# A graph-attention kernel on one core: one short column, its rows moved by SyncE, and three node chunks ahead of the edges

## The chip, the core and the metric

The kernel runs on one core of a Trainium2 chip. The metric is device time in microseconds (us) of one execution. Engines are named TensorE (PE), VectorE (DVE), ScalarE (ACT), GpSimd (POOL) and SyncE (SP). SP computes nothing here, it only issues DMAs; ACT issues DMAs beside its computing; POOL issues the indirect DMAs, which take 128 row numbers from a column of indices and move 128 rows of 32 floats.

## The reference

There are N = 100,000 nodes with 32 features and E = 25,000 edges (src, dst, a 2x32 attribute), sorted by dst. With heads H = 2 and F = 32:

```
h   = relu(layernorm(x))
fs  = (h @ W2s + b2s).reshape(N, 2, 32);  fd = (h @ W2d + b2d).reshape(N, 2, 32)
en, ev = fs[src], fd[dst]
e   = sum(leaky_relu(en + ev, 0.2) * attn, axis=-1)
alpha = softmax of e over the edges with the same dst
msg = softmax(en * edge_attr * alpha, axis=-1)
g   = segment_sum(msg, dst, N).sum(heads)
out = x + (h + g) @ W1 + b1
```

## The kernel before

**Nodes.** All rows of x go through layernorm, relu and the product with W1 in M = 13 chunks (`CHUNKS`, 12 of four units and one of two, a unit being 16 rows on each of 125 partitions). A chunk is loaded (`move`, L490), normalised on DVE (`node_norm`, L1155 to L1166) with squares and roots on ACT, transposed and multiplied on PE, added to x on DVE (`node_adds`, L1174) and stored from ACT's queue (L492). `MBEFORE` chunks come ahead of the first edge group, then chunk `MBEFORE + g` shares the loop with edge group g.

**Edges.** The edges lie on EP = 128 partitions in C = 196 columns, edge after edge along a partition's row, in two blocks: 64 columns (block 0) and CB = 132 (block 1). 25,000 edges leave 88 pads; before, they are the last 88 columns of the last partition (`LASTROW`, `PADS`). Each edge needs two rows of x, one for src and one for dst, in `ends`. POOL gathers a column of 128 rows with one indirect DMA (`gather`, L568). The src rows of the last `SINGLE` = 8 columns are instead fetched one by one by SP (L539, 1,024 DMAs of 128 bytes, their addresses read from `single_idx`, 32 at a time).

The columns form NG = 13 edge groups: groups 0 to 10 of 16 columns, group 11 of 12 (columns 176 to 187) and group 12 of 8 (188 to 195). An edge group begins on DVE with a reduction over its gathered rows (`edge_norm`, L1199), which waits for all of the group's gathers, and group 12 for SP's single rows too. `softmax(0)` comes ahead of group 4, `softmax(1)` after group 12. Then `third(t)` computes messages and runs of sums: the 8 thirds of block 0 (8 columns each) ride along with edge groups 4 to 11, the 11 thirds of block 1 (12 columns each) come after `softmax(1)`, the first one beginning at column 64. Each third ends with one or two additions at L1375, of up to 8 columns, which raise `s_row` and leave finished output rows in `base`.

**Stores of edge rows.** A finished row replaces the node's row in `out`, so all node chunks have to be stored first (`s_store`). Rows that are not the last of a run have the address NOWHERE and are skipped. Columns 0 to 5 (`STORED` = 6) are stored row by row by SP (L553, 768 DMAs), columns 6 to 8 by ACT (L791, 384 DMAs, a few at a time between the thirds), columns 9 to 195 by POOL, one indirect DMA a column (`store_rows`, L634), in order, each after its addition at L1375. `fix_rows` holds the rows that were closed across partitions, two more indirect DMAs, one after block 0 and one at the very end.

**Order on the queues.** POOL: 8 early gathers, a wait for a flag that says whether the edges are unsorted (they are not, so a large branch is jumped over), all other gathers, a wait for `s_store`, all stores. SP: loads, 1,024 single fetches, then this:

```python
            sp.wait_ge(s_row, 1)
            sp.wait_ge(s_row_idx, 16)
            for b in range(XB):
                sp.wait_ge(s_store[b], 32 * len(range(b, M, XB)))
```

and the 768 stores. ACT stores the last node chunk at the top of edge group M - MBEFORE: in the loop over groups stands `if m == M: node_store(m - 1)` with `m = MBEFORE + g`. The addresses of the row-by-row stores come back from memory (`s_row_idx`) after the last chunk's relu.

The flag's chain is: `dst_ext` loaded by SP (six DMAs), a comparison and a sum on DVE (L1022, L1024), a product on PE, the flag on DVE (L1026).

Of the kernel before, what the change touches and what calls it, by code (L numbers as in the profile page):

```python
# [5 lines left out]
def gnn_kernel(nc, x, src, dst, edge_attr, W1, b1, W2s, b2s, W2d, b2d, attn, out):  # L6
# [14 lines left out]

    EP = 128
# [7 lines left out]
    LASTROW = E - EDGE0[1] - (EP - 1) * CB  # L30
    PADS = CB - LASTROW
# [3 lines left out]
    SINGLE = 8  # L35
# [10 lines left out]
    assert C % G == 0 and CA % G == 0 and 0 < LASTROW <= CB and EARLY <= G  # L46
# [64 lines left out]
    MBEFORE = 2  # L111
# [10 lines left out]
    r_e = edge_attr.rearrange("e h f -> e (h f)")  # L122

    ctx = ExitStack()
    with ctx:
# [45 lines left out]

        single_idx = sb("single_idx", [1, EP * SINGLE], i32)

        src_far = sb("src_far", [EP, SINGLE], i32)
        scat_far = sb("scat_far", [EP, POOL0], i32)
# [30 lines left out]
        store_idx = sqm[0:1].rearrange("p n f -> p (n f)")[:, 0:EP * POOL0].bitcast(i32)  # L206
# [107 lines left out]
        src_single = nc.dram_tensor("src_single", [EP * SINGLE, 1], i32, kind="Internal").ap()  # L314
        scat_rows = nc.dram_tensor("scat_rows", [EP * POOL0, 1], i32, kind="Internal").ap()
# [20 lines left out]
        s_far = sem("s_far")  # L336
        s_scat_far = sem("s_scat_far")
# [114 lines left out]
        def rows_full(k):  # L452
            return ((0, EP, CA),) if k == 0 else ((0, EA, CB), (EA, EP - 1, CB), (EP - 1, EP, LASTROW))

        def gathered(g):
            c0, n = GROUPS[g]
            early = EARLY if g == 0 else 0
            single = SINGLE if g == NG - 1 else 0
            return 16 * (2 * (n - early) - single)

        IDX_DMAS = (1, 3 + (PADS > 0))

        def load_indices(engine, k, tile, of, done):
            c0 = COL0[k]
            for p0, p1, n in rows_full(k):
                e0 = EDGE0[k] + p0 * COLS[k]
                engine.dma_start(tile[p0:p1, c0:c0 + n],
                                 of[e0:e0 + (p1 - p0 - 1) * COLS[k] + n].rearrange("(p c) -> p c", c=n)).then_inc(done[k], 16)
            if k == 1 and PADS:
                engine.dma_start(tile[EP - 1:EP, C - PADS:C], of[0:PADS].rearrange("(p c) -> p c", p=1)).then_inc(done[k], 16)  # L470

        EXT_DMAS = 6
# [24 lines left out]
        def _(sp):  # L497
            load_indices(sp, 0, dst_idx, dst, s_dst)

            sp.wait_ge(s_pads, 1)  # L500
            one_row = lambda a, b: dst[a:b].rearrange("(p c) -> p c", p=1)
            sp.dma_start(dst_ext[0:1, 1:CA + 2], one_row(0, CA + 1)).then_inc(s_ext, 16)
            for k, p0, p1 in ((0, 1, EA + 1), (0, EA + 1, EP), (1, 0, EA), (1, EA, EP - 1)):
                n = COLS[k]
                sp.dma_start(dst_ext[p0:p1, EXT0[k]:EXT0[k] + n + 2],
                             bass.AP(tensor=dst.tensor, offset=dst.offset + EDGE0[k] + p0 * n - 1, ap=[[n, p1 - p0], [1, n + 2]])
                             ).then_inc(s_ext, 16)
            sp.dma_start(dst_ext[EP - 1:EP, EXT0[1]:EXT0[1] + LASTROW + 1], one_row(E - LASTROW - 1, E)).then_inc(s_ext, 16)
# [3 lines left out]
            def load_attr(k):  # L512
                for p0, p1, n in rows_full(k):
                    e0 = EDGE0[k] + p0 * COLS[k]
                    sp.dma_start(er[p0:p1, COL0[k]:COL0[k] + n, :],
                                 r_e[e0:e0 + (p1 - p0 - 1) * COLS[k] + n, :].rearrange("(p c) j -> p c j", c=n)
                                 ).then_inc(s_attr[k], 16)
                if k == 1 and PADS:
                    sp.dma_start(er[EP - 1:EP, C - PADS:C, :], r_e[0:PADS, :].rearrange("(p c) j -> p c j", p=1)
                                 ).then_inc(s_attr[1], 16)  # L520
# [4 lines left out]
            load_indices(sp, 1, dst_idx, dst, s_dst)  # L525
            load_attr(0)
            for m in range(1, XB):
                move(sp, m, True)
            load_attr(1)

            sp.wait_ge(s_single_idx, 32)
            for e0 in range(0, EP * SINGLE, AT_ONCE):
                e1 = min(e0 + AT_ONCE, EP * SINGLE)
                _, nodes = nc.values_load_multi_w_load_instructions(
                    single_idx[0:1, e0:e1], engines=[mybir.EngineType.SP], min_val=0, max_val=(N - 1) * ROW_BYTES,
                    skip_runtime_bounds_check_because="src has nodes of x")
# [18 lines left out]
            sp.wait_ge(s_single_scat, 16 * EP * STORED)  # L555

        @block.gpsimd
        def _(pool):
# [22 lines left out]
            with pool.If(flag != 0):  # L581
# [3 lines left out]
                for k in (0, 1):  # L585
                    nc.gpsimd.iota(iota_i[:, block_cols(k)], pattern=[[1, COLS[k]]], base=EDGE0[k], channel_multiplier=COLS[k]
                                   ).then_inc(s_iota, 1)
                nc.gpsimd.iota(iota_o, pattern=[[1, PIECE]], base=0, channel_multiplier=0).then_inc(s_iota, 1)
# [12 lines left out]
                for k in (0, 1):  # L601
                    rows_of = lambda v: v[EDGE0[k]:EDGE0[k] + EP * COLS[k], :].rearrange("(p c) w -> p (c w)", p=EP)
                    nc.gpsimd.dma_start(src_idx[:, block_cols(k)], rows_of(src_sorted)).then_inc(s_reload, 16)
                    nc.gpsimd.dma_start(flat(er[:, block_cols(k), :]), rows_of(attr_sorted)).then_inc(s_reload, 16)
                one = lambda a, b: dst_sorted[a:b, :].rearrange("(p c) w -> p (c w)", p=1)
                nc.gpsimd.dma_start(dst_ext[0:1, 1:CA + 2], one(0, CA + 1)).then_inc(s_reload, 16)
                for k, p0 in ((0, 1), (1, 0)):
                    n = COLS[k]
                    nc.gpsimd.dma_start(dst_ext[p0:p0 + EP - 1, EXT0[k]:EXT0[k] + n + 2],
                                        bass.AP(tensor=dst_sorted.tensor, offset=dst_sorted.offset + EDGE0[k] + p0 * n - 1,  # L610
                                                ap=[[n, EP - 1], [1, n + 2]])).then_inc(s_reload, 16)
                nc.gpsimd.dma_start(dst_ext[EP - 1:EP, EXT0[1]:EXT0[1] + CB + 1], one(EP * C - CB - 1, EP * C)).then_inc(s_reload, 16)
# [31 lines left out]
            for t, (c0, n) in enumerate(GROUPS3):  # L644
# [15 lines left out]
        def _(act):  # L660
            load_indices(act, 0, src_idx, src, s_src)
            load_indices(act, 1, src_idx, src, s_src)
# [12 lines left out]
            act.wait_ge(s_far, 1)  # L675
            act.dma_start(src_single.rearrange("(p c) w -> p (c w)", c=SINGLE), src_far[:]).then_inc(s_single_idx, 16)
            act.wait_ge(s_single_idx, 16)
            act.dma_start(single_idx[0:1, 0:EP * SINGLE], src_single.rearrange("(a p) w -> a (p w)", a=1)).then_inc(s_single_idx, 16)
# [92 lines left out]
            act.wait_ge(s_scat_far, 1)  # L771
            for c, n in ((0, STORED), (STORED, ASTORED)):
                act.dma_start(scat_rows[EP * c:EP * (c + n), :].rearrange("(p c) w -> p (c w)", c=n), scat_far[:, c:c + n]
                              ).then_inc(s_scat_dram, 16)

# [19 lines left out]
            for g, (c0, n) in enumerate(GROUPS):  # L795
# [29 lines left out]
                if m == M - 1:  # L825

                    act.wait_ge(s_scat_dram, 32)
# [173 lines left out]
        def _(dve):  # L1001
# [3 lines left out]
            V.memset(dst_ext[96:EP, EXT0[1] + LASTROW:C + 4], NOWHERE).then_inc(s_pads, 1)  # L1005
# [24 lines left out]
            with dve.If(flag != 0):  # L1030
                for k in (0, 1):
                    dve.wait_ge(s_attr[k], 16 * IDX_DMAS[k])
                dve.wait_ge(s_border, 16)
                dve.wait_ge(s_iota, 3)
# [8 lines left out]
                        lambda: V.tensor_scalar(smaller, own_dst, float(N), None, ALU.is_ge),  # L1043
                        lambda: V.scalar_tensor_tensor(place, own_no, -float(E), smaller, ALU.add, ALU.mult))
# [25 lines left out]
                dve.wait_ge(s_reload, 16 * 9)  # L1070
# [13 lines left out]
            V.tensor_scalar(src_far[:], src_idx[:, SINGLE0:C], float(ROW_BYTES), None, ALU.mult).then_inc(s_far, 1)  # L1084
# [5 lines left out]
            real, keep, moved = reset[:], reset_head[:], reset_tail[:]  # L1090
            both = [block_cols(k) for k in (0, 1)]
            step(V.tensor_scalar(mask[:], here[0], border_f[:], None, ALU.is_equal))
            for k, b in enumerate(both):
                step(V.tensor_scalar(real[:, b], here[k], float(N), None, ALU.is_lt))
                step(V.tensor_tensor(cont[:, b], here[k], prev[k], ALU.is_equal))
                step(V.tensor_tensor(cnext[:, b], here[k], following[k], ALU.is_equal))
            step(V.tensor_tensor(cont[:], cont[:], real, ALU.mult))
            step(V.tensor_tensor(cnext[:], cnext[:], real, ALU.mult))
# [17 lines left out]
            V.tensor_scalar(scat_far[:], moved[:, 0:POOL0], float(NOWHERE), float(ROW_BYTES), ALU.add, ALU.mult  # L1116
                            ).then_inc(s_scat_far, 1)
            dve.wait_ge(s_scat_far, 1)
# [65 lines left out]
            def edge_norm(g):  # L1184
# [11 lines left out]
                dve.wait_ge(s_gather[g], gathered(g))  # L1196
                if g == NG - 1:
# [45 lines left out]
            def softmax(k):  # L1243
# [7 lines left out]
                if k:  # L1251

# [242 lines left out]
```

## Time and profile before

| | |
|---|---|
| time, three runs | 729.79 us median (729.54 to 730.4) |
| the profiled execution | 730.42 us, its span 728.8 us |
| granted TensorE clock, mean | 0.69 of full speed |
| busy share of the span | POOL 75%, DVE 68%, PE 43%, PE's weight loads 34%, ACT 25% |
| instructions | 10,319 |

The span runs from the first to the last profiled instruction. Register reads and DMA issues of SP and ACT do not count as busy; POOL's indirect DMAs do.

### The profile page before, as it was taken

The numbers are of one execution on the slowest core, as the hardware profiler recorded it, in microseconds if no ns is written. First come the engines' busy times: TensorE is split into PE (matmuls) and PEld (weight loads), VectorE is DVE, ScalarE is ACT, GpSimd is POOL, SyncE is SP. The second block draws the span as 40 slices with busy tenths as digits, with TensorE's granted clock in tenths as the row PEclk, the third lists the DMA queues.
The fourth block names the chain that finished last, engine by engine and source line by source line (L and its number), as shares of the span: only waits on it lengthen the run. The fifth ranks groups of instructions, "written<-read, shape, count | busy, mean of one in ns | idle before, by whom it ended". The sixth has DMA issues, their size and how long they took to land.

```text
span 728.8 us, 10319 instructions
## 1 busy us (share of the span) xinstructions
PE 309.8 (43%) x1873; PEld 250.4 (34%) x1873; DVE 494.7 (68%) x790; ACT 182.6 (25%) x278; POOL 549.7 (75%) x579
## 2 busy tenths in 40 slices
PE   0055559562546447370837473765112211112820
PEld 0055347451344336260635353543011100112710
DVE  6844998848868486847787785764876666766540
ACT  2112332212134142423333332432112111131110
POOL 6777777777777777777777777777777777777776
PEclk9996787795768858695768777876655555555555
DMA  5983440432041322222040301110000000000000
GB/s 142 277 162 79 120 126 15 126 72 70 13 106 36 70 71 71 70 70 72 14 128 13 98 15 35 50 41 8 9 10 10 13 14 13 13 12 13 15 13 11
DMA packets 28117, 42.20 MB, mean 58 GB/s; under 512 B 15246, under 2 KB 24542, under 8 KB 24794
## 3 DMA queue, kind: packets, MB, share of 16 engines
q10 hardware_dynamic: 5351, 22.80, 10.5%
q0 software_dynamic: 18336, 8.85, 7.7%
q1 hardware_dynamic: 4364, 9.89, 5.6%
q14 instruction: 51, 0.42, 0.2%
q8 instruction: 15, 0.25, 0.1%
HBM read 26.08 MB, written 16.05 MB: 58 GB/s over the span
## 4 chain that ended last, share of the span: by engine, by line
POOL 48%; issue 20%; DVE 10%; PE 8%; ACTq 8%; ACT 4%; DMA 1%; POOLq 0%; DVEq 0%
POOL ends L568 46%; ACTq L791 7%; PE ps_b L929 2%; POOL out_dram L634 2%; PE ps_en L994 2%; PE ps_te L922 1%; ACT ends L762 1%; PE ps_s L964 1%; ACT ut L768 1%; ACTq L784 1%; DVE ends L1334 1%; DVE fwd L1456 1%; DVE er L1448 1%; DVE er L1324 1%; DVE ps_few L1322 0%
## 5 line engine op out<-in xcount | busy, mean ns | idle before, releaser
L568 POOL DMA_INDIRECT ends<-in_x_dram,dst_idx x196 | 186.3, 951 | 59.8 <-issue 59.8
L634 POOL DMA_INDIRECT out_dram<-ends,scat_idx x187 | 182.8, 977 | 57.1 <-issue 56.5
L568 POOL DMA_INDIRECT ends<-in_x_dram,src_idx x188 | 177.9, 946 | 59.2 <-issue 57.0
L897 PE MATMUL ps_te<-ident,xce 128*128 128x128 f32 x98 | 27.5, 435 | 158.6 <-DVE xce L1209 141.8
L876 PE MATMUL ps_om<-w_blocks,htm 128*125 128x128 f32 x400 | 76.3, 318 | 0.0
L897 PEld LDWEIGHTS ps_te<-ident,xce 128*128 128x128 f32 x98 | 17.5, 217 | 165.8 <-DVE xce L1209 144.2
L922 PE MATMUL ps_te<-ident,ends 128*128 128x128 f32 x49 | 15.7, 394 | 131.6 <-ACT ends L762 126.7
L1174 DVE TENSOR_TENSOR xm<-ps_om,xm 125x512 f32<-125x512 f32 x50 | 33.4, 686 | 51.7 <-PE ps_om L876 51.7
L876 PEld LDWEIGHTS ps_om<-w_blocks,htm 128*125 128x125 f32 x400 | 65.1, 205 | 0.0
L863 PE MATMUL ps_tm<-ident,xcm 125*128 125x125 f32 x200 | 35.4, 306 | 46.9 <-DVE xcm L1166 35.9
L922 PEld LDWEIGHTS ps_te<-ident,ends 128*128 128x128 f32 x49 | 7.3, 189 | 135.7 <-ACT ends L762 129.3
L703 ACT ACTIVATE htm<-ps_tm 128x500 f32<-128x500 f32 x50 | 29.4, 588 | 74.5 <-PE ps_tm L863 74.5
L875 PE MATMUL ps_om<-bias_parts,ones 128*125 128x128 bf16 x200 | 46.2, 231 | 0.0
L863 PEld LDWEIGHTS ps_tm<-ident,xcm 125*128 125x128 f32 x200 | 26.3, 159 | 51.1 <-issue 23.5
L964 PE MATMUL ps_s<-w2s_blocks,hte 128*128 128x256 f32 x98 | 39.4, 494 | 0.0
L964 PE MATMUL ps_s<-w2d_blocks,hte 128*128 128x256 f32 x98 | 38.9, 488 | 0.0
L1375 DVE TENSOR_TENSOR ends<-ps_b,ends 128x256 f32<-128x256 f32 (+1 forms) x30 | 11.2, 374 | 39.8 <-PE ps_b L929 39.8
L719 ACT ACTIVATE small_s<-ps_s 128x512 f32<-128x512 f32 (+1 forms) x25 | 14.7, 589 | 89.9 <-PE ps_s L964 89.9
L1199 DVE TENSOR_REDUCE ps_few<-ends 128x32 f32<-128x1024 f32 (+2 forms) x13 | 15.1, 1160 | 30.8 <-DMA ends<-in_x_dram,dst_idx 30.8
L690 ACT ACTIVATE sqm<-xcm 125x2048 f32<-125x2048 f32 (+1 forms) x13 | 24.0, 1845 | 42.0 <-DVE xcm L1158 42.0
L1161 DVE TENSOR_REDUCE varm<-sqm 125x64 f32<-125x2048 f32 (+1 forms) x13 | 28.6, 2203 | 8.5 <-ACT sqm L690 8.5
L929 PE MATMUL ps_b<-w_blocks,ut 128*128 128x128 f32 x98 | 27.5, 414 | 13.3 <-ACT ut L768 13.3
(204 smaller groups left out, 828.5 us busy)
## 6 DMA issues: line engine op xcount, KB each, us to landing
ends<-in_x_dram SPq DMA_DIRECT2D x1024, 0.1 KB
out_dram<-ends SPq DMA_DIRECT2D x768, 0.1 KB
out_dram<-xm ACTq DMA_DIRECT2D x12, 896.0 KB
xm<-in_x_dram ACTq DMA_DIRECT2D x9, 896.0 KB
out_dram<-ends ACTq DMA_DIRECT2D x384, 0.1 KB
er<-in_edge_attr_2x_dram SPq DMA_DIRECT2D x1, 3696.0 KB
ends<-in_x_dram,dst_idx POOLq DMA_INDIRECT x196, 2.4
ends<-in_x_dram,src_idx POOLq DMA_INDIRECT x188, 2.4
```

The lines of the kernel that those rows point to most:

```text
L568: nc.gpsimd.indirect_dma_start(ends[:, side, j, :], None, x, bass.IndirectOffsetOnAxis(ap=idx[:, j:j + 1], axis=0)).then_inc(done, 16)
L634: nc.gpsimd.indirect_dma_start(out, bass.IndirectOffsetOnAxis(ap=idx, axis=0), of, None, bounds_check=largest, oob_is_err=False).then_inc( ...
L703: nc.scalar.activation(htm[u % 2][:], ps_tm[:, 0:4 * PN], ACT.Relu).then_inc(s_htm, 1)
L791: act.dma_start(out_bytes[ds(v, ROW_BYTES)], base[p:p + 1, j, :].bitcast(u8), bounds_check="skip_entire_dma").then_inc(s_act_scat, 16)
L863: t = nc.tensor.transpose(ps_tm[:, g * PN:(g + 1) * PN], flat(xcm[:, a:a + G, :]), ident[0:PN, 0:PN])
L875: nc.tensor.matmul(o, ones[:, 0:PN], biased("b1"), start=True, stop=False)
L876: mm = nc.tensor.matmul(o, htm[u % 2][:, g * PN:(g + 1) * PN], w1_blocks[:], start=False, stop=True)
L897: t = nc.tensor.transpose(ps_te[:, o * EP:(o + 1) * EP], flat(xce[:, side, c + a * G:c + (a + 1) * G, :]), ident[0:EP, 0:EP])
L922: mm = nc.tensor.transpose(ps_te[:, a * EP:(a + 1) * EP], flat(run_t[k][u % 2][:, c + a * G:c + (a + 1) * G, :]), ident[0:EP, 0:EP])
L929: mm = nc.tensor.matmul(ps_b[0:EP, a * G * F:(a + 1) * G * F], ut[:, a * EP:(a + 1) * EP], w1_blocks[:], start=True, stop=True)
L964: mm = nc.tensor.matmul(o, rows_t[a], w[:], start=False, stop=f == len(factors) - 1)
L1174: V.tensor_tensor(o, ps_om[u % 2][0:PN, :], o, ALU.add).then_inc(s_done, 1)
```

## The change

The 88 pads are moved: column 64, the first of block 1, becomes a short one. Its partitions 0 to 39 (`SHORT` = 40) hold edges, the other 88 hold nothing; all other columns are full. Partitions from 40 on have one edge fewer in block 1, so their rows begin one edge earlier in memory with a step of CB - 1, and the loads of indices, attributes and `dst_ext` are cut accordingly (`IDX_DMAS` stays at 4 for block 1, `EXT_DMAS` goes from 6 to 8).

- POOL no longer gathers column 64 (src and dst) and no longer stores it. SP fetches its 2 x 40 rows one by one, ahead of its other fetches, and stores its 40 rows after its other stores.
- `SINGLE` goes from 8 to 7: SP fetches the src rows of seven columns, POOL gathers the eighth.
- `MBEFORE` goes from 2 to 3.
- DVE sets up `short_real`, `short_pad` and `short_low` (six small memsets, two waits, at its start), clears column 64 of `ends`, computes the addresses in four instructions where there was one, and has one more instruction for the stores' addresses. It drops `real` (two comparisons, two products). In `softmax(1)` one small instruction puts the missing rows' scores at -BIG, and `fix_base` of block 1 takes two small instructions in place of a copy. The first third of block 1 carries with `short_real` in place of `cont`, at the same number of instructions.
- ACT's two DMAs for the fetch addresses become three, its two for the store addresses three.
- The branch for unsorted edges is changed too; it is not taken.

```diff
-    SINGLE = 8
+    SINGLE = 7
-    MBEFORE = 2
+    MBEFORE = 3
...
         def gathered(g):
             c0, n = GROUPS[g]
             early = EARLY if g == 0 else 0
             single = SINGLE if g == NG - 1 else 0
-            return 16 * (2 * (n - early) - single)
-
-        IDX_DMAS = (1, 3 + (PADS > 0))
+            short = 2 if g == GA else 0
+            return 16 * (2 * (n - early) - single - short)
+
+        IDX_DMAS = (1, 4)
...
+        EXT_DMAS = 8
...
+            for e0 in range(0, 2 * SHORT, AT_ONCE):
+                e1 = min(e0 + AT_ONCE, 2 * SHORT)
...
+                for e, v in enumerate(nodes, e0):
+                    p, side = e // 2, e % 2
+                    sp.dma_start(ends[p:p + 1, side, SHORT_COL, :].bitcast(u8), x_bytes[ds(v, ROW_BYTES)]).then_inc(s_short, 16)
...
-            sp.wait_ge(s_single_scat, 16 * EP * STORED)
+            sp.wait_ge(s_row, FIRST3[T0[1]] + 1)
+            for e0 in range(0, SHORT, STORED_AT_ONCE):
...
+                for p, v in enumerate(nodes, e0):
+                    sp.dma_start(out_bytes[ds(v, ROW_BYTES)], base[p:p + 1, SHORT_COL, :].bitcast(u8), bounds_check="skip_entire_dma"
+                                 ).then_inc(s_single_scat, 16)
+            sp.wait_ge(s_single_scat, 16 * (EP * STORED + SHORT))
...
-                    if side == 0 and j >= SINGLE0:
+                    if j == SHORT_COL or side == 0 and j >= SINGLE0:
                         continue
...
                     for j in range(max(c0 + c, POOL0), c0 + c + m):
+                        if j == SHORT_COL:
+                            continue
                         store_rows(scat_idx[:, j:j + 1], base[:, j, :], s_scat[t])
...
+            V.memset(short_real[:], 0.0).then_inc(s_short_set, 1)
+            V.memset(short_pad[:], 1.0).then_inc(s_short_set, 1)
+            V.memset(short_low[:], -BIG).then_inc(s_short_set, 1)
+            dve.wait_ge(s_short_set, 3)
...
             dve.wait_ge(s_src[1], 16 * IDX_DMAS[1])
-            V.tensor_scalar(src_far[:], src_idx[:, SINGLE0:C], float(ROW_BYTES), None, ALU.mult).then_inc(s_far, 1)
+            V.memset(ends[:, :, SHORT_COL, :], 0.0).then_inc(s_far, 1)
+            V.tensor_scalar(src_far[:, 2:2 + SINGLE], src_idx[:, SINGLE0:C], float(ROW_BYTES), None, ALU.mult).then_inc(s_far, 1)
...
                 dve.wait_ge(s_gather[g], gathered(g))
+                if g == GA:
+                    dve.wait_ge(s_short, 16 * 2 * SHORT)
...
                 if k:
+
+                    low = score[:, :, SHORT_COL]
+                    step(V.scalar_tensor_tensor(low, low, short_real[:, 0:1], short_low[:], ALU.mult, ALU.add))
...
-                V.tensor_copy(fix_base[:, k, :], base[:, COL0[k], :]).then_inc(s_softmax, 1)
+                if k:
+
+                    step(V.tensor_scalar(fix_base[:, k, :], base[:, SHORT_COL + 1, :], short_pad[:, 0:1], None, ALU.mult))
+                    V.scalar_tensor_tensor(fix_base[:, k, :], base[:, SHORT_COL, :], short_real[:, 0:1], fix_base[:, k, :],
+                                           ALU.mult, ALU.add).then_inc(s_softmax, 1)
```

## Rows read from the trace of the kernel before

**Rows 1.** The page, busy time of each engine.

```profile
PE 309.8 (43%) x1873; PEld 250.4 (34%) x1873; DVE 494.7 (68%) x790; ACT 182.6 (25%) x278; POOL 549.7 (75%) x579
```

**Rows 2.** The waits of POOL: line, releaser: total us, times, longest.

```profile
POOL ends L568 <- issue: 116.8, 383, 0.3
POOL out_dram L634 <- issue: 57.1, 187, 0.3
POOL out_dram L634 <- DVE ends L1375: 0.6, 2, 0.3
```

**Rows 3.** Groups of POOL's instructions: busy us, mean ns, idle before.

```profile
L568 POOL DMA_INDIRECT ends<-in_x_dram,dst_idx x196 | 186.3, 951 | 59.8 <-issue 59.8
L634 POOL DMA_INDIRECT out_dram<-ends,scat_idx x187 | 182.8, 977 | 57.1 <-issue 56.5 <-DVE ends L1375 0.6
```

**Rows 4.** Timeline of POOL: start us, duration us; idle before in brackets.

```profile
14.12 0.95 POOL L568 DMA_INDIRECT ends<-in_x_dram,src_idx  x1 [0.30 <-issue]
...
483.82 0.94 POOL L568 DMA_INDIRECT ends<-in_x_dram,dst_idx  x1 [0.30 <-issue]
485.07 1.01 POOL L634 DMA_INDIRECT out_dram<-ends,scat_idx  x1 [0.30 <-issue]
...
710.86 0.97 POOL L634 DMA_INDIRECT out_dram<-ends,scat_idx  x1 [0.30 <-issue]
...
726.20 0.97 POOL L634 DMA_INDIRECT out_dram<-fix_rows,fix_idx  x1 [0.30 <-issue]
```

**Rows 5.** Timeline of DVE, its last finished rows.

```profile
704.01 0.42 DVE L1375 TENSOR_TENSOR ends<-ps_b,ends 128x256 f32<-128x256 f32 x1 [2.94 <-PE ps_b L929]
705.39 0.29 DVE L1375 TENSOR_TENSOR ends<-ps_b,ends 128x128 f32<-128x128 f32 x1 [0.95 <-PE ps_b L929]
...
708.32 0.19 DVE L1388 TENSOR_TENSOR fix_rows<-ps_tm,fix_base 128x32 f32<-128x32 f32 x1 [0.72 <-PE ps_tm L941]
```

**Rows 6.** SP's issues: by line (first and last start us), timeline, its wait.

```profile
L539 SPq DMA_DIRECT2D ends<-in_x_dram x1024: 227/228/4524, 18.4 to 468.7; - x171
L553 SPq DMA_DIRECT2D out_dram<-ends x768: 73/222/279, 482.5 to 724.2; - x192
482.51 17.44 SPq L553 DMA_DIRECT2D out_dram<-ends  x76
600.03 49.89 SPq L553 DMA_DIRECT2D out_dram<-ends  x144
SPq L545 <- DMA out_dram<-xm: 11.3, 1, 11.3
```

**Rows 7.** The start of edge groups 10, 11, 12 on DVE; all its waits for gathers.

```profile
446.24 1.23 DVE L1199 TENSOR_REDUCE ps_few<-ends 128x32 f32<-128x1024 f32 x1 [4.88 <-DMA ends<-in_x_dram,dst_idx]
476.86 0.95 DVE L1199 TENSOR_REDUCE ps_few<-ends 128x24 f32<-128x768 f32 x1
498.03 0.68 DVE L1199 TENSOR_REDUCE ps_few<-ends 128x16 f32<-128x512 f32 x1
DVE ps_few L1199 <- DMA ends<-in_x_dram,dst_idx: 30.8, 5, 10.8
```

**Rows 8.** DVE: second chunk begins, edge group 0 begins, a step of the last chunk.

```profile
49.66 2.28 DVE L1155 TENSOR_REDUCE ps_few<-xm 125x64 f32<-125x2048 f32 x1
...
70.48 1.22 DVE L1199 TENSOR_REDUCE ps_few<-ends 128x32 f32<-128x1024 f32 x1
...
460.10 0.36 DVE L1164 RECIPROCAL ps_few<-stdm 125x32 f32<-125x32 f32 x1 [2.84 <-ACT stdm L695]
```

**Rows 9.** POOL's gathers: ns min/median/max, and us from issue to landing.

```profile
L568 POOL DMA_INDIRECT ends<-in_x_dram,dst_idx x196: 940/945/1367, 5.2 to 483.8; - x196
DMA to landing us min/median/max: 2.2/2.4/8.0
```

**Rows 10.** DVE: the flag, and the copy into fix_base of block 1.

```profile
6.02 0.15 DVE L1026 TENSOR_SCALAR unsorted<-ps_te 1x1 int32<-1x1 f32 x1 [0.28 <-PE ps_te L851]
...
524.39 0.18 DVE L1309 COPY fix_base<-ends 128x32 f32<-128x32 f32 x1 [0.23 <-DVE ends L1300]
```

More of the change, by code:

```diff
@@ L45, in gnn_kernel, with rows_of_block, second @@
     POOL0 = STORED + ASTORED
-    assert C % G == 0 and CA % G == 0 and 0 < LASTROW <= CB and EARLY <= G
+    assert C % G == 0 and CA % G == 0 and 0 < SHORT < EP and EARLY <= G
+    def rows_of_block(k):
+        if k == 0:
+            return ((0, EP, 0, CA),)
+        def second(p0, p1):
+            if p1 <= SHORT:
+                return p0, p1, EDGE0[1] + p0 * CB, CB
+            return p0, p1, EDGE0[1] + SHORT + p0 * (CB - 1) - 1, CB - 1
+        return tuple(second(*p) for p in ((0, 32), (32, SHORT), (SHORT, SHORT + 80), (SHORT + 80, EP)))
     def block_cols(k):
@@ L458, in gathered, with load_attr, load_ext, part @@
             single = SINGLE if g == NG - 1 else 0
-            return 16 * (2 * (n - early) - single)
-        IDX_DMAS = (1, 3 + (PADS > 0))
+            short = 2 if g == GA else 0
+            return 16 * (2 * (n - early) - single - short)
+        IDX_DMAS = (1, 4)
         def load_indices(engine, k, tile, of, done):
[L464 to L472, printed above, removed]
+            for p0, p1, e0, step in rows_of_block(k):
+                engine.dma_start(tile[p0:p1, block_cols(k)],
+                                 bass.AP(tensor=of.tensor, offset=of.offset + e0, ap=[[step, p1 - p0], [1, COLS[k]]])
+                                 ).then_inc(done, 16)
+        def load_attr(engine, k, of, done):
+            for p0, p1, e0, step in rows_of_block(k):
+                engine.dma_start(flat(er[p0:p1, block_cols(k), :]),
+                                 bass.AP(tensor=of.tensor, offset=of.offset + e0 * HF,
+                                         ap=[[step * HF, p1 - p0], [1, COLS[k] * HF]])).then_inc(done, 16)
+        EXT_DMAS = 8
+        def load_ext(engine, of, done):
+            def part(p0, p1, c, n, e, step):
+                engine.dma_start(dst_ext[p0:p1, c:c + n],
+                                 bass.AP(tensor=of.tensor, offset=of.offset + e, ap=[[step, p1 - p0], [1, n]])).then_inc(done, 16)
+            part(0, 1, 1, CA + 1, 0, CA)
+            part(1, EA + 1, 0, CA + 2, CA - 1, CA)
+            part(EA + 1, EP, 0, CA + 2, (EA + 1) * CA - 1, CA)
+            c = EXT0[1]
+            part(0, SHORT, c, CB + 2, EDGE0[1] - 1, CB)
+            first = EDGE0[1] + SHORT * CB
+            part(SHORT, SHORT + 80, c + 2, CB, first, CB - 1)
+            part(SHORT + 80, EP - 1, c + 2, CB, first + 80 * (CB - 1), CB - 1)
+            part(EP - 1, EP, c + 2, CB - 1, E - CB + 1, CB - 1)
+            part(SHORT, EP, c, 2, first - 1, CB - 1)
         def here_of(v, k):
@@ L497, in _ @@
         def _(sp):
-            load_indices(sp, 0, dst_idx, dst, s_dst)
+            load_indices(sp, 0, dst_idx, dst, s_dst[0])
             sp.wait_ge(s_pads, 1)
[L501 to L507, printed above, removed]
@@ L508, in _ @@
-            sp.dma_start(dst_ext[EP - 1:EP, EXT0[1]:EXT0[1] + LASTROW + 1], one_row(E - LASTROW - 1, E)).then_inc(s_ext, 16)
+            load_ext(sp, dst, s_ext)
             sp.dma_start(border[:], dst[EDGE0[1] - 1:EDGE0[1]].rearrange("(a c) -> a c", a=1).to_broadcast([EP, 1])
                          ).then_inc(s_border, 16)
[L512 to L520, printed above, removed]
@@ L523, in _ @@
             sp.wait_ge(s_w, WEIGHT_DMAS)
             move(sp, 0, True)
-            load_indices(sp, 1, dst_idx, dst, s_dst)
-            load_attr(0)
+            load_indices(sp, 1, dst_idx, dst, s_dst[1])
+            load_attr(sp, 0, edge_attr, s_attr[0])
             for m in range(1, XB):
                 move(sp, m, True)
-            load_attr(1)
-            sp.wait_ge(s_single_idx, 32)
+            load_attr(sp, 1, edge_attr, s_attr[1])
+            sp.wait_ge(s_single_idx, 48)
+            for e0 in range(0, 2 * SHORT, AT_ONCE):
+                e1 = min(e0 + AT_ONCE, 2 * SHORT)
+                _, nodes = nc.values_load_multi_w_load_instructions(
+                    single_idx[0:1, e0:e1], engines=[mybir.EngineType.SP], min_val=0, max_val=(N - 1) * ROW_BYTES,
+                    skip_runtime_bounds_check_because="src and dst have nodes of x")
+                for e, v in enumerate(nodes, e0):
+                    p, side = e // 2, e % 2
+                    sp.dma_start(ends[p:p + 1, side, SHORT_COL, :].bitcast(u8), x_bytes[ds(v, ROW_BYTES)]).then_inc(s_short, 16)
@@ L601, in _ @@
                 for k in (0, 1):
[L602 to L612, printed above, removed]
+                    load_indices(nc.gpsimd, k, src_idx, src_sorted, s_reload)
+                    load_attr(nc.gpsimd, k, attr_sorted, s_reload)
+                load_ext(nc.gpsimd, dst_sorted, s_reload)
                 nc.gpsimd.dma_start(border[:], bass.AP(tensor=dst_sorted.tensor, offset=dst_sorted.offset + EDGE0[1] - 1,
@@ L1069, in _ @@
                     dve.wait_ge(s_colscat, 48 * c + 48)
-                dve.wait_ge(s_reload, 16 * 9)
+                dve.wait_ge(s_reload, 16 * (2 * sum(IDX_DMAS) + EXT_DMAS + 1))
                 for k in (0, 1):
```

89 lines of the change are left out of this document (56 added, 33 removed).

## The prediction

> **What bounds the kernel now.** I began with the busy shares [rows 1]. POOL is first with 75%, DVE second with 68%. A share says little here, since POOL pays a gap before each of its instructions that does not count as busy, so I read POOL's waits next. Its gathers have 383 gaps that wait for nothing (116.8 us), its stores 187 (57.1 us), each 0.30 us, and only 0.6 us in all is put down to another engine [rows 2]. The reader is to see that POOL is never held up: the gaps are its own pace. Busy time and gaps together are the whole span. A gather costs 0.945 + 0.30 = 1.25 us [rows 4, 9], a store 0.972 + 0.30, which is 1.28 us from one start to the next: from 710.86 to 726.20 there are twelve steps, 15.34 / 12 = 1.278 [rows 4].
>
> So POOL is a queue of 384 gathers, 187 stores and 2 fix rows, and the kernel ends with its last instruction at 726.20 plus 0.97 of work, and then its landing. The chain of work that ended last also passes through DVE, PE and ACT between 446 and 705 us, which suggests a compute bound for the second half. I check that against the two timelines: the last third's first eight columns are ready at 704.01 + 0.42 = 704.43 [rows 5] and POOL takes them up at 710.86 [rows 4]. Compute leads POOL by 6.4 us at the closest place that matters, the end, and the last fix rows, ready at 708.5 [rows 5], lead their instruction at 726.20 by 17.7. The 0.6 us of waits on L1375 [rows 2] are its ordinary gaps, no longer than 0.3 each. Compute is the second bound, by 6.4 us.
>
> There is a third. SP fetches from 18.4 to 468.7 us, waits 11.3 us for the last node chunk to be stored, and stores from 482.5 to 724.2 [rows 6]. Its last issue lies 2.0 us before POOL's last. Whatever is given to SP has to find room there.
>
> **The change, part by part.**
>
> *POOL's queue.* Column 64 takes away two gathers, SINGLE going from 8 to 7 gives one back: 384 + 1 - 2 = 383. Stores: 187 - 1 = 186. The saving is 1.25 + 1.28 = 2.53 us. Nothing on POOL is added, in the part that runs. The bounds: a few gathers take longer than 0.945, up to 1.367 [rows 9]; for all gathers to dst together this is 186.3 - 196 x 0.945 = 1.1 us, and for the stores 182.8 - 187 x 0.972 = 1.0 us [rows 3]. If these irregularities come out differently the saving moves by perhaps half of it either way, 1.5 to 3.5 us.
>
> *SP's fetches.* 80 + 7 x 128 = 976 in place of 1,024, 48 fewer. At (468.7 - 18.4) / 1,023 = 0.44 us each [rows 6] they end 21 us earlier, at 447.7. The longer preparation of the addresses (three more instructions on DVE, one more DMA on ACT) may delay the start at 18.4; each small DVE instruction is near the 0.18 us of the copy into fix_base, a DMA lands in 2.4 us as the gathers do [rows 9, 10]. Between 0 and 3 us; I take 1, since SP issues its large loads meanwhile. The end of the fetches is then 448.7. The short column's 80 are first in line and needed by edge group 4, far behind them.
>
> *The third node chunk.* Total node work stays. One chunk more comes ahead of edge group 0: the second chunk took from 49.66 to 70.48, 20.8 us [rows 8], so edge groups 0 to 2 begin about 20.8 us later. This is off POOL's path, because POOL's gathers wait for no computation. DVE waits 30.8 us in five places for gathers [rows 7], more than 20.8, so it is caught up by the later groups. In return the last chunk rides with group 9 and is stored at the top of group 10, about 440 us, when before it was stored at the top of group 11, behind DVE's start at 476.86 [rows 7]. The wait of 11.3 us [rows 6] goes: SP's stores start at 448.7, when the fetches end, and not at 482.5. POOL's wait for the node chunks, met now 2.6 us before its first store (482.5 against 485.07) [rows 4, 6], is then met by tens of us.
>
> *SP's stores.* 768 + 40 = 808. The mean pace was (724.2 - 482.5) / 767 = 0.315 us [rows 6], which gives 254.6 us and an end at 703.3. The quickest stretch, with ACT storing nothing, was 17.44 / 76 = 0.23; the slowest, among ACT's stores, 49.89 / 144 = 0.346 [rows 6]. At the slowest pace throughout it would be 448.7 + 279.9 = 728.6. I take the mean: a stretch from 448.7 to about 511, before ACT's stores begin, is like the quick one. SP then ends about 21 us ahead of POOL. Cost nothing, covered by POOL's queue. Without the moved chunk it would be 482.5 + 254.6 = 737.1.
>
> *Compute.* Group 10 still waits for its gathers, now two fewer before it: 446.24 - 2.5 = 443.7 [rows 7]. It carries no node chunk any more; the wait of 2.84 us and its reciprocal of 0.36 alone [rows 8] are 3.2 us less. The last gather of group 11 begins eight gathers ahead of the last one at 483.82 [rows 4], at 473.83, and lands 2.4 us later [rows 9] at 476.2; two fewer make it 473.7. So group 11 can begin at 473.7 in place of 476.86, 3.1 us earlier, and group 12 at 494.9 in place of 498.03; its own last gather lands at 483.82 + 2.4 - 1.25 = 485.0, well before. Against this stand one instruction for the low scores and one more for fix_base on the way through softmax(1), near 0.2 us each [rows 10]. Compute ends about 2.7 us earlier, POOL 2.5: the lead stays near 6.5 us.
>
> *The start.* Six memsets, two waits, and two more DMAs for dst_ext stand ahead of the flag. It is ready at 6.02 + 0.15 = 6.17 us [rows 10]; POOL asks for it before its gather at 14.12 [rows 4]. About 7.9 us of cover. Two DMA issues at 0.23 us or somewhat more [rows 6], and six memsets below 0.2 us, are under 3 us. Nothing. The dropped comparisons and products on DVE lie off the path as well.
>
> **The sum.** The profiled execution took 730.42 us, 1.62 more than its span. 730.42 - 2.53 = 727.89. The median of the runs lies 0.63 below the profiled execution, at 729.79; the forecast for the median is 729.79 - 2.53 = 727.26, some 727.3 (its span 726.3), 0.35% less.
>
> **Rivals.**
>
> *Compute takes POOL's place.* If the late start of the first edge groups is not caught up, or the last gathers land late, the thirds end later. Landing took up to 8.0 us against a median of 2.4 [rows 9], 5.6 more. Group 12 alone would hide it (485.0 + 5.6 is before 494.9), group 11 would begin at 479.3, 2.4 later than now. POOL, 2.5 us earlier, eats its lead of 6.4 to 3.9, this takes it to 1.1: still no wait. It decides only when compute is over 3.9 us later than before, and at 6.4 later it gives no change, 729.8. For it speaks that DVE is nearly late already at groups 11 and 12 (no wait ahead of their L1199); against it that the moved chunk leaves just these groups lighter.
>
> *The gain is lost in irregularities.* A dozen instructions of 1.3 us in place of 0.95 and the result stands within 0.2% of before, 728.4 to 729.8.
>
> *SP's stores slow POOL's gathers (the other side).* From 448.7 on, SP stores at a quick pace while POOL has (483.5 - 448.7) / 1.25 = 28 gathers to go; before, the two never overlapped for more than 2.6 us [rows 4, 6]. At the longest gather seen, 1.367 us, each costs 0.42 more [rows 9]: 28 x 0.42 = 11.8, less 2.5, ends at 739.1. It cancels the gain from 0.09 us each. Against it: the gathers hold 0.945 while SP fetches all the time, and POOL's stores hold 0.97 under SP's stores [rows 4]. The Trainium skill's page DMA: Bandwidth & Descriptors, under Queues, rings and completion order, says that each DMA engine takes its queue rows in turn, a packet at a time. By that rule SP's stores would push back the landing of a gather and not POOL's own instruction, and the sum stays as it is; a delay of landings is the rival above.
>
> *SP ends last.* If its stores start as late as before (482.5), or run at the slowest pace throughout, the last issue comes at 737.1 or 728.6 instead of 724.2. At 737.1 the end lies 10.9 us behind POOL's old last start of 726.20, at 740.7. It decides from a start of about 470 on (724.3 - 254.6). Against it stands the whole of the moved chunk: its storing depends on ACT's order in the loop, which is fixed.
>
> **How the numbers follow.** The forecast gets 0.80. Compute in POOL's place 0.06 and the irregularities 0.06, both within 0.2%. Slowed gathers 0.05, SP last 0.03. A measurement here can tell about 0.2%, 1.5 us, from no change. Faster 0.80, same 0.12, slower 0.08. The forecast's own bounds are savings of 1.5 to 3.5 us, 726.3 to 728.3. The range takes in part of the unchanged cases and a little below: 726.0 to 729.2.
>
> **What would show it.** POOL: 383 gathers and 186 stores at unchanged means of 0.95 and 0.98 us, first store at about 483.8, no wait for DVE. SP: its stores begin near 449, end near 703. DVE: group 0 begins near 91, group 11 near 474. Last addition at L1375 near 702.7, POOL's last instruction near 723.7. I would be wrong if POOL shows waits on L1375 near the end, if its gathers after 449 grow beyond 1.0 us, or if SP's last issue lies behind 723.

## The result and the profile after

The changed kernel takes 727.70 us (median of 6 runs, 727.16 to 727.87), the one before 729.84 us in 6 runs (729.32 to 730.89). The ratio is 0.9968, with a 95% interval of 0.9955 to 0.9981: 1.4 to 3.3 us faster. The forecast was 727.3, within 726.0 to 729.2. The profiled execution took 727.16 us at a span of 725.5.

First the waits of POOL after the change (line, releaser: total us, times, longest), the answer to [rows 2]:

```profile
POOL ends L605 <- issue: 116.5, 382, 0.3
POOL out_dram L664 <- issue: 57.3, 188, 0.3
POOL ends L605 <- DMA src_idx<-in_src_dram: 2.2, 1, 2.2
```

The fixed gaps of 0.3 us are still all there is, and no wait for DVE is listed on the stores. Its groups (busy us, mean ns, idle before), against [rows 3]:

```profile
L605 POOL DMA_INDIRECT ends<-in_x_dram,dst_idx x195 | 185.0, 949 | 59.4 <-issue 59.4
L664 POOL DMA_INDIRECT out_dram<-ends,scat_idx x186 | 181.4, 975 | 56.7 <-issue 56.7
L605 POOL DMA_INDIRECT ends<-in_x_dram,src_idx x188 | 178.0, 947 | 59.2 <-issue 57.0 <-DMA src_idx<-in_src_dram 2.2
```

195 + 188 = 383 gathers and 186 stores at unchanged means. The timeline of POOL at the passage from gathers to stores and at its end, against [rows 4]:

```profile
482.06 1.24 POOL L605 DMA_INDIRECT ends<-in_x_dram,dst_idx  x1 [0.31 <-issue]
483.61 1.01 POOL L664 DMA_INDIRECT out_dram<-ends,scat_idx  x1 [0.30 <-issue]
...
707.63 0.97 POOL L664 DMA_INDIRECT out_dram<-ends,scat_idx  x1 [0.30 <-issue]
...
722.96 0.97 POOL L664 DMA_INDIRECT out_dram<-fix_rows,fix_idx  x1 [0.30 <-issue]
```

The first store moved from 485.07 to 483.61, 1.46 us for one gather; the last instruction from 726.20 to 722.96, 3.24 us in all. The count accounts for 2.53 of it. The other 0.7 is scatter in the few instructions that are longer than usual: over 0.945 and 0.972 apiece they add 0.7 us in the gathers to dst and 0.6 in the stores, where they added 1.1 and 1.0 before. The first row of the chain that ended last now reads:

```profile
POOL 75%; issue 24%; DMA 0%; POOLq 0%
```

From end to end it stays on POOL. Before, the chain left POOL at 446 us for the computing engines and came back at 705, though POOL was never held up. It came back here:

```profile
705.75 0.97 POOL L634 DMA_INDIRECT out_dram<-ends,scat_idx  x1 [0.30 <-DVE ends L1375]
```

The addition named there is the last one, which ends at 705.68 and makes columns ready that POOL takes from 721.07 on. It merely falls into POOL's ordinary gap. A chain can cross over where two engines happen to be within a gap of each other, so the distance between "row ready" and "row taken" has to be read from the timelines.

The other two candidates, as they are now. DVE's edge groups 9 to 12, its last rows, and SP's issues by line (ns min/median/max, first and last start), against [rows 5 to 7]:

```profile
403.28 1.23 DVE L1248 TENSOR_REDUCE ps_few<-ends 128x32 f32<-128x1024 f32 x1 [4.83 <-DMA ends<-in_x_dram,dst_idx]
...
443.30 1.23 DVE L1248 TENSOR_REDUCE ps_few<-ends 128x32 f32<-128x1024 f32 x1 [9.32 <-DMA ends<-in_x_dram,dst_idx]
...
473.25 0.96 DVE L1248 TENSOR_REDUCE ps_few<-ends 128x24 f32<-128x768 f32 x1 [7.60 <-DMA ends<-in_x_dram,dst_idx]
...
493.69 0.68 DVE L1248 TENSOR_REDUCE ps_few<-ends 128x16 f32<-128x512 f32 x1
...
700.17 0.42 DVE L1438 TENSOR_TENSOR ends<-ps_b,ends 128x256 f32<-128x256 f32 x1 [2.95 <-PE ps_b L964]
...
704.47 0.19 DVE L1451 TENSOR_TENSOR fix_rows<-ps_tm,fix_base 128x32 f32<-128x32 f32 x1 [0.72 <-PE ps_tm L976]
```

```profile
L559 SPq DMA_DIRECT2D ends<-in_x_dram x80: 227/228/7442, 23.9 to 73.5; - x80
...
L567 SPq DMA_DIRECT2D ends<-in_x_dram x896: 227/228/1433, 75.9 to 455.3; - x180
...
L581 SPq DMA_DIRECT2D out_dram<-ends x768: 73/222/306, 457.8 to 699.6; - x192
...
L590 SPq DMA_DIRECT2D out_dram<-ends x40: 73/222/268, 701.9 to 713.8; - x40
```

Compute delivers the last eight columns at 700.59 and POOL takes them at 707.63: a lead of 7.0 us, 6.4 before. SP's last issue lies 9.2 us ahead of POOL's, where it was 2.0 before.

### The profile page after: what moved, and what is told of

Same layout as the page of the kernel before. It is cut to its first block, busy times and chain, and to the rows that moved or that the text cites. A ratio compares the mean times of both kernels' runs of the same rounds, so it can differ in the third digit from the quotient of the medians.

```text
span 725.5 us, 10314 instructions
## 1 busy us (share of the span) xinstructions
PE 306.9 (42%) x1873; PEld 248.8 (34%) x1873; DVE 494.6 (68%) x798; ACT 182.8 (25%) x278; POOL 547.1 (75%) x577
## 4 chain that ended last, share of the span: by engine, by line
POOL 75%; issue 24%; DMA 0%; POOLq 0%
POOL ends L605 50%; POOL out_dram L664 25%; DMA src_idx<-in_src_dram 0%; POOLq L688 0%; POOLq L617 0%; POOLq L618 0%; POOLq L659 0%; POOLq L661 0%; POOLq L679 0%; POOLq L653 0%
## 5 line engine op out<-in xcount | busy, mean ns | idle before, releaser
L605 POOL DMA_INDIRECT ends<-in_x_dram,dst_idx x195 | 185.0, 949 | 59.4 <-issue 59.4
L1221 DVE TENSOR_TENSOR xm<-ps_om,xm 125x512 f32<-125x512 f32 x50 | 33.5, 687 | 54.6 <-PE ps_om L911 54.5
L898 PEld LDWEIGHTS ps_tm<-ident,xcm 125*128 125x128 f32 x200 | 26.7, 162 | 64.7 <-DVE xcm L1213 26.5
L789 ACT ACTIVATE ends<-ends 128x768 f32<-128x768 f32 (+1 forms) x19 | 14.3, 753 | 70.8 <-DVE ends L1392 54.4
```

What stands on the lines that cost most here:

```text
L605: nc.gpsimd.indirect_dma_start(ends[:, side, j, :], None, x, bass.IndirectOffsetOnAxis(ap=idx[:, j:j + 1], axis=0)).then_inc(done, 16)
L898: t = nc.tensor.transpose(ps_tm[:, g * PN:(g + 1) * PN], flat(xcm[:, a:a + G, :]), ident[0:PN, 0:PN])
L1221: V.tensor_tensor(o, ps_om[u % 2][0:PN, :], o, ALU.add).then_inc(s_done, 1)
```

## The experiments

Each kernel is the changed one with the edit shown, unless it is said otherwise. They ran in three groups, each on one chip with runs of the kernel before among them, whose medians were 730.13 us (the changed kernel again, the node chunk on the kernel before, and the two in which POOL handles the short column), 730.08 (the chunk moved back, the stores left out, the further column) and 730.28 (DVE made late, the fourth chunk).

**The changed kernel again.**

> The changed kernel once more, as the yardstick for the other kernels beside it. Theory (POOL's queue alone sets the end): 2.0 to 3.2 us below the kernel before. Rival (the first result was scatter between chips or sittings): within 1.5 us of it.

727.17 us (726.86 to 727.38), before 730.13 beside it; ratio 0.9959 (0.9946 to 0.9973), 2.0 to 3.9 us. It holds, and 727.17 is the yardstick for the rest. The changed kernel itself did not run in the second and third group, so differences against it there are between chips; the ratios to before are not. POOL's last instruction begins at 722.97 again.

**Only the node chunk moved, on the kernel before.**

```diff
-    MBEFORE = 2
+    MBEFORE = 3
```

> The kernel before with MBEFORE = 3 and nothing else, so POOL's count stays at 384 gathers, 187 stores and 2 fix rows. Theory: the time stays within 1 us of before, the last POOL instruction begins at 726.2 give or take 0.7, SP's stores begin near 471 in place of 482.5 and end near 712. Rival (the order of the node chunks gives the gain, by freeing the tail): 2 us or more faster.

729.81 us; ratio 0.9994 (0.9985 to 1.0003). No change that can be told. SP's issues of that line and POOL's last instruction in its trace:

```profile
L553 SPq DMA_DIRECT2D out_dram<-ends x768: 73/222/290, 471.8 to 713.9; - x192
```

```profile
725.85 0.97 POOL L634 DMA_INDIRECT out_dram<-fix_rows,fix_idx  x1 [0.30 <-issue]
```

SP ends 10.3 us earlier than in [rows 6], and nothing comes of it, since POOL has the same count. The move makes room, it does not shorten.

**The changed kernel with the chunk moved back.**

```diff
-    MBEFORE = 3
+    MBEFORE = 2
```

> The changed kernel with MBEFORE back at 2. POOL's count is that of the changed kernel. Theory (SP ends last once its stores start late): SP's stores start near 482 and need the 256 us that they need in the changed kernel, so its last issue is near 738 and the time near 741, 11 us slower than before. Rival (SP has room anyway, the moved chunk is not needed): within 1 us of the changed kernel.

739.4 us (4 runs, 736.8 to 739.95) where 741 was expected; ratio 1.0113 (1.0091 to 1.0136), slower than before by 6.6 to 9.9 us. POOL's last instruction, and SP's stores by line:

```profile
722.77 0.97 POOL L664 DMA_INDIRECT out_dram<-fix_rows,fix_idx  x1 [0.30 <-issue]
```

```profile
L581 SPq DMA_DIRECT2D out_dram<-ends x768: 73/222/297, 480.9 to 722.9; - x192
...
L590 SPq DMA_DIRECT2D out_dram<-ends x40: 73/222/268, 725.2 to 737.1; - x40
```

POOL ends at its new, early time; the kernel ends with SP, whose wait for the last node chunk to be stored is back, at 21.5 us. So the rival "SP ends last" is real as a mechanism, and it is the moved chunk that keeps it out. The short column needs it.

**POOL stores the short column; POOL moves all of it.**

```diff
-                        if j == SHORT_COL:
-                            continue
...
-            sp.wait_ge(s_single_scat, 16 * (EP * STORED + SHORT))
+            sp.wait_ge(s_single_scat, 16 * EP * STORED)
```

together with SP's 40 stores taken out, and in the second kernel also

```diff
-                    if j == SHORT_COL or side == 0 and j >= SINGLE0:
+                    if side == 0 and j >= SINGLE0:
```

with SP's 80 fetches and the clearing of column 64 taken out.

> The changed kernel, but POOL stores column 64 in one instruction and SP does not store its 40 rows. POOL's count is one up. Theory: 1.28 us slower than the changed kernel, so 0.9 to 1.7 us faster than before; SP ends near 700. Rival (SP's last stores share in setting the end): as fast as the changed kernel or faster, since SP has 12 us less to do.

> The changed kernel, but POOL gathers column 64 on both sides and stores it; SP neither fetches nor stores it. POOL's count is three up on the changed kernel. Theory: 2 x 1.25 + 1.28 = 3.8 us slower than the changed kernel, 1.0 to 1.7 us slower than before. Rival (POOL's instructions are not what the time hangs on): less than 2 us slower than the changed kernel.

One instruction more: 728.77 us (11 runs), 1.6 above the yardstick where 1.28 was expected, ratio to before 0.9983 (0.9974 to 0.9992). Three more: 731.16 us (11 runs), 4.0 above the yardstick where 3.8 was expected, ratio to before 1.0010 (1.0001 to 1.0019), that is one instruction more than before and 1.0 us slower. SP's issues by line in the second, and POOL's last instruction:

```profile
L558 SPq DMA_DIRECT2D ends<-in_x_dram x896: 227/228/7562, 27.4 to 422.5; - x180
...
L572 SPq DMA_DIRECT2D out_dram<-ends x768: 73/222/283, 443.2 to 685.4; - x192
```

```profile
728.05 0.97 POOL L646 DMA_INDIRECT out_dram<-fix_rows,fix_idx  x1 [0.30 <-issue]
```

SP's last store comes 28 us earlier than in the changed kernel, and the kernel is slower all the same: only POOL's count tells. This kernel keeps the rest of the change and has one instruction more than the kernel before, and it is slower than that by about one instruction, so the rest of the change costs nothing that can be told.

**POOL stores three and twelve columns fewer.**

```diff
-                        if j == SHORT_COL:
+                        if j == SHORT_COL or j in (100, 120, 140):
                             continue
```

and `range(66, 186, 10)` in the second.

> The changed kernel; POOL leaves out its stores of columns 100, 120 and 140, so those edge rows stay the node rows. POOL's count is three down. Theory: 3.8 us faster than the changed kernel, no wait of POOL for DVE. Rival (SP, whose last row lands near 716, or compute is next at once): under 2 us faster.

> The changed kernel; POOL leaves out its stores of the twelve columns 66, 76, and so on to 176. By its count POOL would end 15.3 us earlier. Theory (compute is the second bound, 7.0 us behind): POOL waits for L1438 at the last third and the time is 7.0 us below the changed kernel, near 720.3. Rival (compute has more room than the timelines show, since its pace suits itself to POOL's DMAs): 10 us or more faster.

Three fewer: 723.36 us (723.08 to 723.54), ratio to before 0.9906 (0.9892 to 0.9919), 3.8 us below the yardstick and 4.3 below the first result, where 3.8 was expected. Twelve fewer: 722.20 us (720.44 to 723.06), ratio 0.9885 (0.9867 to 0.9903), not 15.3 us faster but 5.0 below the yardstick. POOL's end in the first, then POOL and DVE in the second:

```profile
718.90 0.97 POOL L664 DMA_INDIRECT out_dram<-fix_rows,fix_idx  x1 [0.30 <-issue]
```

```profile
669.59 0.97 POOL L664 DMA_INDIRECT out_dram<-ends,scat_idx  x1 [4.40 <-DVE ends L1438]
...
687.35 0.97 POOL L664 DMA_INDIRECT out_dram<-ends,scat_idx  x1 [4.02 <-DVE ends L1438]
...
702.05 0.42 DVE L1438 TENSOR_TENSOR ends<-ps_b,ends 128x256 f32<-128x256 f32 x1 [2.95 <-PE ps_b L964]
...
702.76 0.97 POOL L664 DMA_INDIRECT out_dram<-ends,scat_idx  x1 [1.67 <-DVE ends L1438]
...
718.07 0.97 POOL L664 DMA_INDIRECT out_dram<-fix_rows,fix_idx  x1 [0.30 <-issue]
```

Compute is the next bound, as the theory had it: each of these thirds is taken up right after its addition. The size was off by 2 us. The theory took the addition at 700.17 from one trace; here the same program of the computing engines reaches it at 702.05, in the yardstick at 701.26, in the kernel with three stores fewer at 699.44. The end of compute scatters by over 2 us between these four profiles. The last instruction of POOL's queue lies between 722.77 and 723.62 in the five profiles with the changed kernel's count and no wait on the way.

**One more column handed to SP.**

```diff
-    SINGLE = 7
+    SINGLE = 8
```

> The changed kernel with SINGLE = 8, so POOL has one gather less and SP 128 fetches more. Theory (SP's room is used up): at 0.42 us each the fetches end 54 us later, near 510, edge group 12 begins 18 us later, SP's stores end near 768 and the time is near 770. Rival (fetches run at SP's issue pace of 0.23 us when the traffic has thinned): they end 30 us later, time near 745.

765.56 us; ratio 1.0496 (1.0471 to 1.0521). POOL saves an instruction of 1.25 us and the kernel loses 38 against the changed one. SP's issues by line, and a row of POOL's waits:

```profile
L567 SPq DMA_DIRECT2D ends<-in_x_dram x1024: 227/228/1361, 75.6 to 503.6; - x171
...
L581 SPq DMA_DIRECT2D out_dram<-ends x768: 73/222/335, 506.2 to 748.2; - x192
...
L590 SPq DMA_DIRECT2D out_dram<-ends x40: 73/222/268, 750.4 to 762.4; - x40
```

```profile
POOL out_dram L664 <- DVE ends L1438: 6.7, 4, 3.2
```

The fetches end 48 us later than in the first trace and 52 later than in the yardstick's (54 expected), the stores with them. Edge group 12 begins at 504.83, 11 us later (18 expected), late enough for POOL to wait. The pace of 0.42 us a fetch was right: (503.6 - 75.6) / 1,023. SP is full.

**DVE made late ahead of softmax(1).**

```diff
                 dve.wait_ge(s_score, FIRST[(GA, NG)[k]])
+                if k:
+                    for _ in range(3):
+                        step(V.tensor_tensor(flat(leak[:]), flat(leak[:]), flat(leak[:]), ALU.max))
```

and 10 in the second.

> The changed kernel with three added maxima of leak with itself (128 x 1024, near 1.2 us each) on DVE ahead of softmax(1): compute is 3.7 us later. Theory (compute leads POOL by 7.0 us at the last third): no change, within 0.5 us of the changed kernel. Rival (compute and POOL are coupled throughout): 2 us or more slower.

> The changed kernel with ten such maxima: compute is 12.4 us later. Theory: the lead of 7.0 us is used up and the rest shows, 5.4 us slower than the changed kernel. Rival: all of it shows (12 us), or none.

Three: 728.06 us, ratio to before 0.9971 (0.9959 to 0.9982), while the changed kernel had 0.9968 and 0.9959. Beside 3.7 us of added work stand 0.4 to 0.9 us, where at most 0.5 was expected, and they do not come by a wait for DVE: the addition comes at 704.16, POOL's last instruction at 723.62, and the waits for DVE sum to one ordinary gap of 0.3. Its gathers to dst took 185.7 us in place of 184.9 (yardstick) or 185.0, which is most of it, and its interval takes in both ratios of the changed kernel. Ten: 733.43 us, ratio 1.0039 (1.0027 to 1.0051), 5.7 to 6.3 slower than the changed kernel where 5.4 was expected. DVE and POOL in its timeline:

```profile
510.88 12.58 DVE L1297 TENSOR_TENSOR leak<-leak 128x1024 f32<-128x1024 f32 x10
...
713.51 0.43 DVE L1441 TENSOR_TENSOR ends<-ps_b,ends 128x256 f32<-128x256 f32 x1 [2.88 <-PE ps_b L964]
...
714.21 0.97 POOL L664 DMA_INDIRECT out_dram<-ends,scat_idx  x1 [0.69 <-DVE ends L1441]
```

DVE's added work is 12.6 us, and about half of it shows. The lead was the cover that the argument took it for.

**A fourth node chunk ahead.**

```diff
-    MBEFORE = 3
+    MBEFORE = 4
```

> The changed kernel with MBEFORE = 4. The first edge groups begin another 21 us late, and DVE has 21.7 us of waits for gathers left. Theory: the lateness is caught up but for 0 to 3 us by group 12, SP's stores start when its fetches end as before, the time stays within 0.5 us of the changed kernel. Rival (the waits left do not absorb it, since the later groups are as long as their gathers): compute ends 10 us later and the time is 3 us or more slower.

727.25 us; ratio 0.9955 (0.9942 to 0.9968): as fast as the changed kernel. DVE begins edge group 0 at 118.8 us, 25 later than with three chunks, and the last groups within 1.4 us of their old time (timeline):

```profile
443.77 1.23 DVE L1248 TENSOR_REDUCE ps_few<-ends 128x32 f32<-128x1024 f32 x1 [0.62 <-DMA ends<-in_x_dram,dst_idx]
...
473.78 0.96 DVE L1248 TENSOR_REDUCE ps_few<-ends 128x24 f32<-128x768 f32 x1 [7.08 <-DMA ends<-in_x_dram,dst_idx]
...
495.06 0.68 DVE L1248 TENSOR_REDUCE ps_few<-ends 128x16 f32<-128x512 f32 x1
```

DVE's waits for gathers fall from 21.7 us in three places to 7.7 in two. Node work put ahead of the edges is paid out of these waits: ahead of group 10 they sum to 25.9 us in the kernel before, 4.8 with three chunks and nothing with four, and little is left behind it.

No experiment points to a faster version. A further column off POOL would be worth 1.25 or 1.28 us and would have to be moved by SP, which has 9.2 us to spare and needs 0.42 us for each of 128 fetches or 0.31 for each of 128 stores, 54 or 40 us.

## Why the prediction was right

**POOL's count sets the time.** Shown from several sides: against the yardstick the differences are +4.0, +3.0, +1.6 and -3.8 us for +3, +2 (the kernel before), +1 and -3 instructions, about 1.3 us each within what the medians can tell. The forecast of 2.53 us stands against 2.14 between the medians of the first result and 2.96 in the second. The profile's 3.24 shows how much one execution's irregular instructions add or take: 0.7 us, in favour of the change. The rival that the gain would be lost in them needed 1.1 us or more against it. The dozen long instructions named there would cost 12 x 0.35 = 4.2 us, more than the whole gain, so that sum does not fit the rival's own times.

**The third chunk costs nothing and is needed.** Both halves hold: alone it changes nothing (0.9994), and without it the change is a loss (1.0113). DVE begins edge group 0 at 93.59 us (91 forecast), waits for its gathers again from group 9 on (4.8 us ahead of group 10, where it waited 25.9 before, so the 20.8 us of the chunk are paid as forecast), and begins groups 10 to 12 at 443.30, 473.25 and 493.69 where 443.7, 473.7 and 494.9 were forecast.

**Compute as the second bound.** The lead is 7.0 us in the first trace (6.5 forecast). The experiments with DVE made late and with twelve stores left out show where it ends. What the prediction missed is that this lead moves by over 2 us between executions, so that a forecast resting on 1 or 2 us of it would have been worth little. One sum there is off without touching the forecast: the lead of 3.9 less 2.4 us leaves 1.5, not 1.1.

**SP's room was mis-sized.** This is the step that was off. SP's stores were to start at 448.7 and end at 703.3; they started at 457.8 and ended at 713.8. Laid against the sum, 4.5 of the 9.1 us at the start lie in the start of the fetches (23.9, forecast 19.4), 2.1 in their duration (431.4 for 429.3), and 2.5 between the last fetch and the first store, a piece that the sum left out although the rows have it (482.5 - 468.7 - 11.3).

The start was sized by three small instructions on DVE and a DMA more on ACT. The addresses go through memory, and SP's own large loads are in flight at the same time. ACT's and SP's issues there, from the timeline, and SP's wait:

```profile
10.08 0.35 ACTq L709 DMA_DIRECT2D src_single<-src_far  x1
...
14.18 0.23 ACTq L712 DMA_DIRECT2D single_idx<-src_single  x1
...
16.73 1.49 SPq L487 DMA_DIRECT2D er<-in_edge_attr_2x_dram  x4
23.91 6.13 SPq L559 DMA_DIRECT2D ends<-in_x_dram  x19
```

```profile
SPq L554 <- DMA single_idx<-src_single: 3.5, 1, 3.5
```

4.1 us pass from the second write to the read. SP issues its last load at 17.9, about 2 us later than before, and then waits 3.5 us for the read's landing, a wait that the trace before does not have; in the other kernels with the short column's fetches it is 3.4 to 8.4 us.

The late start is not what held the fetches back, though. In the yardstick they start at 26.5, 2.6 us later still, and end at 451.4, 3.9 earlier. What all the kernels have is a stall in the first 35 fetches, in the timeline before (first line) and after (second):

```profile
28.03 15.07 SPq L539 DMA_DIRECT2D ends<-in_x_dram  x4
```

```profile
34.09 20.51 SPq L559 DMA_DIRECT2D ends<-in_x_dram  x5
```

Before, four issues take 15.1 us and the stall lets go at 43.1. In the changed kernel five take 20.5, until 54.6; in the yardstick it lets go at 54.0, in spite of the later start. It is as late where POOL moves the short column (54.3), and it stays at 43.4 where only the node chunk moved on the kernel before. So neither the 80 fetches nor the third chunk makes it late. Heavy traffic lasts longer too: the DMA share from 50 to 60 us is 0.93 where it was 0.42. Which of the remaining edits, the recut loads or the later addresses, does it was not tried, and stays open.

SP kept 9.2 us of room of the 21 forecast. With 10 us less again it would have been the bound, as the two-chunk kernel shows.

**A wrong reading of SP's pace.** The prediction took the quick first stretch of the stores (0.23 us each) for one without ACT's stores beside it, and expected more of that quick pace from an earlier start. The 768 stores took 241.7 us before, 241.8 after, 242.0 with two chunks and 242.2 where they began at 443.2. In the last of these cases, 69 us of the stores lay ahead of ACT's first row store (511.8); before, where ACT's began at 511.1, it was 29 us. Starting time and company make no difference; the mean, which the sum used, was right (256.0 us for 808, 254.6 forecast). Stores early in the list are quick wherever they are run: the first 76 take 17 us from 443.2 as from 482.5. Their issues last 73 ns at least and 222 in the median [rows 6], and skipped rows would explain the quick ones, but no kernel tried it.

**SP's stores do not slow POOL's gathers.** This rival needed 0.09 us for each of 28 gathers. The busy time of POOL in the same stretch before (SP fetching until 468.7) and after (SP storing from 457.8), columns as busy us and count, PE clock, DMA share, GB/s:

```profile
450.00:484.00 34.00, 25.67 (x28) 0.75 0.22 59
```

```profile
450.00:484.00 34.00, 25.77 (x28) 0.65 0.10 15
```

0.1 us in all. The landings of these gathers, before and after:

```profile
DMA to landing us min/median/max: 2.3/2.4/4.3
```

```profile
DMA to landing us min/median/max: 2.2/2.4/3.6
```

They are not pushed back either; there was less traffic beside them than before. The slowest landing of the changed kernel's gathers, 10.3 us, comes before 60 us, under the large loads:

```profile
DMA to landing us min/median/max: 2.4/4.0/10.3
```

There POOL's own gathers keep a median of 0.944 or 0.945 us. That is the direction which the Trainium skill's page DMA: Bandwidth & Descriptors (Queues, rings and completion order) gives, where each DMA engine takes its queue rows in turn: traffic delays the data, and POOL's own instruction goes on. The trace agrees for that stretch, though it does not show which transfer delayed the slowest landing. Of SP's stores beside the gathers it shows no such delay.

## What to carry to other kernels

When one queue issues instructions at a fixed pace without a wait, the time is its count times its pace, and removing one is worth that pace, as long as the others have room. Read that room from the timelines, as the distance between "ready" and "taken" and between the last issues, since neither busy shares nor the chain that ended last show it. Work that is handed to a second queue must be paid from that queue's room, and here an edit worth nothing by itself, one node chunk moved ahead, provided it.

## What the runs showed of the hardware that was not expected

POOL's indirect DMAs kept their pace to 0.1 us in the 34 us from 450 on, whether SP fetched or stored beside them: 0.945 us for a gather of 128 rows in the median, 0.972 for a store, and 0.30 of gap after each. SP's row-by-row stores of the same list take 241.7 to 242.2 us wherever they start, between 443.2 and 482.5 us. A small read from memory issued at 14.18 us, while large loads were in flight, held SP up for 3.5 us, where the same read before, issued at 10.48, did not hold it up. Under those loads four or five of SP's 128-byte fetches take 15 to 21 us to issue, up to 7.4 us for one (changed kernel), and how long this lasts matters more for the end of the fetches than when they start.
